# Values of a window-attention kernel made in 64x64 quadrants, copied by ScalarE, with 54-column weights

### Which function is being tuned?

```python
def block(x):                                   # (32, 56, 56, 48)
    win = window_partition(roll(layer_norm(x))) # (-1, 49, 48)
    q, k, v = split(win @ qkv_w + qkv_b)        # 6 heads of 8
    attn = (q * 8 ** -0.5) @ k.T + rel_bias     # + shift mask in blocks one and three
    out = softmax(attn) @ v
    x = x + roll_back(window_reverse(out @ proj_w + proj_b))
    return x + gelu(layer_norm(x) @ fc1 + b1) @ fc2 + b2
```

### What does the change do?

`value` makes each image's V from that image's 48 rows alone, so the operands take one of four 64 x 64 parts of the array (two row halves by two column halves). Image i lands in bank i of pA, on the partition side i for even windows and on the other side for odd ones. The scores of odd windows change sides in the same way, and `select` gets a second form for them. The copy into V3 moves from VectorE, two instructions, to ScalarE, four instructions, at the head of its iteration. V3 holds 2 x 27 = 54 columns a head instead of 64. `value` now also waits for lo_done, which was waited for ahead of var2 before.

The diff, cut to its core (left out: how columns of parameters and constants are laid out for the 27-column halves, and `select` with its second form):

```diff
+VB = HC + HP
+VW = 2 * VB
-        wv = sb("wv", [R, NPH, 2, C])
+        wv = sb("wv", [R, NPH, C])
-        V3 = sb("V3", [M2, 4, 2 * P, HP, HI])
+        V3 = sb("V3", [M2, 4, 2 * P, HP, VW])
...
+            def evac_v(j):                      # ScalarE
+                act.wait_ge(v_mm, gv(j, 1, 1))
+                if j.before(1):
+                    act.wait_ge(lined, 1)
+                for side in range(2):
+                    for odd in range(2):
+                        r, i = HI * side, side ^ odd
+                        src = strided(pA[r:r + N, i, C * J * odd:C * J * odd + 1], [[HC, 2 * J], [D, HP], [1, D]])
+                        dst = strided(V3[r:r + N, j.mod(4), 2 * J * odd, 0, VB * i:VB * i + 1],
+                                      [[HP * VW, 2 * J], [VW + D, HP], [1, D]])
+                        last = act.activation(dst, src, ACT.Copy)
+                last.then_inc(v_done, 1)
...
             def iteration(a, b, c, d, e, f):    # ScalarE
+                if b:
+                    evac_v(b)
                 if e:
                     square(e, ctr2_mm, pB, sq2, sq2_done)
...
-            def evac_v(j):                      # VectorE
-                dve.wait_ge(v_mm, gv(j, 1, 1))
-                for i in range(2):
-                    r = HI * i
-                    src = strided(pA[r:r + N, 0, 0:1], [[HC, 2 * P], [D, HP], [1, D]])
-                    dst = strided(V3[r:r + N, j.mod(4), 0, 0, 32 * i:32 * i + 1], [[HP * HI, 2 * P], [HI + D, HP], [1, D]])
-                    last = dve.tensor_copy(dst, src)
-                last.then_inc(v_done, 1)
...
                 if b:
-                    evac_v(b)
                     maxima(b, 0, c)
...
             def scores1(j, k, c):               # scores2 in the same way
                 for q in range(4):
                     for i in range(2):
-                        last = mm(pS[HI * i:HI * i + N, q, S1:S1 + WN].rearrange("p (h n) -> p h n", n=N),
+                        side = HI * (i ^ (k & 1))
+                        last = mm(pS[side:side + N, q, S1:S1 + WN].rearrange("p (h n) -> p h n", n=N),
...
             def values(j):
-                                last = mm(pA[HI * hh:HI * hh + HI, wh, N * k:N * (k + 1)],
-                                          V3[:, j.mod(4), 2 * (J * wh + k) + hh, h, :],
+                                last = mm(pA[HI * hh:HI * hh + VW, wh, N * k:N * (k + 1)],
+                                          V3[:, j.mod(4), 2 * (J * (k & 1) + (J * wh + k) // 2) + hh, h, :],
                                           E[:, j.mod(2), k, 2 * wh + hh, h, :], start=(h == 0), stop=(h == HP - 1))
...
             def value(j):
                 t = j.t
-                for w in range(P):
-                    x = strided(xn1[:, w, 0, 0:1], [[1, N]])
-                    for i in range(2):
-                        last = mm(pA[HI * i:HI * i + N, 0, C * w:C * (w + 1)], x, wv[:, t, i], start=True, stop=True)
+                ready()
+                for m in range(J):
+                    for odd in range(2):
+                        w, o = 2 * m + odd, C * (J * odd + m)
+                        for i in range(2):
+                            r, side = HI * i, HI * (i ^ odd)
+                            x = strided(xn1[r:r + C, w, 0, 0:1], [[1, N]])
+                            last = mm(pA[side:side + N, i, o:o + C], x, wv[r:r + C, t], start=True, stop=True)
                 last.then_inc(v_mm, 1)
...
             def iteration(a, b, c, d, e, f):    # TensorE
                     if c:
                         pe.wait_ge(qm_done, gv(c, 2, 1))
+                    if e:
+                        pe.wait_ge(lo_done, gv(e, 1, 1))
                     value(b)
...
                     if c:
                         pe.wait_ge(qm_done, gv(c, 2, 2))
-                    pe.wait_ge(lo_done, gv(e, 1, 1))
                     var2(e)
```

More of the change, by code:

```diff
@@ L122, in build @@
         stackr = sb("stackr", [128, 128], fp32r)
-        select = sb("select", [M2, 2 * N])
+        select = sb("select", [M2, 2, 2 * N])
         spread = sb("spread", [128, 128])
@@ L198, in build @@
         zeroed = sem("zeroed")
+        lined = sem("lined")
         const_in = sem("const_in")
@@ L239, in headcol @@
         def headcol(t, j, v, o=0):
-            heads = [q // 2 if j == BV else q % 2 for q in range(4)]
-            return [(cols[32 * q:32 * q + HC, t, j:j + 1],
-                     v[o + HC * hh:o + HC * hh + HC].rearrange("(c a) -> c a", a=1)) for q, hh in enumerate(heads)]
+            rows = [(HI * hh + VB * i if j == BV else HI * i + 32 * hh, hh) for i in range(2) for hh in range(2)]
+            return [(cols[r:r + HC, t, j:j + 1], v[o + HC * hh:o + HC * hh + HC].rearrange("(c a) -> c a", a=1))
+                    for r, hh in rows]
         par = []
@@ L251, in build @@
                         par.append((tile[r:r + C, t, 32 * hh:32 * hh + HC], wqkv[:, o:o + HC]))
-                    at, o = HI * hh + r // 2, 2 * C + HC * hh
+                    at, o = HI * hh + (VB if r else 0), 2 * C + HC * hh
                     par.append((wvh[0:C, t, at:at + HC], wqkv[:, o:o + HC]))
@@ L269, in build @@
                   (headmask[:, :], A["headmask"]), (minus[:, :], A["minus"]), (kcol[:, :], A["kcol"]),
-                  (stack[:, :], A["stack"]), (select[:, :], A["select"]), (spread[:, :], A["spread"]),
+                  (stack[:, :], A["stack"]), (select[:, :, :], A["select"]), (spread[:, :], A["spread"]),
                   (regions[0:N, :, :], A["regions"]), (regions[HI:M2, :, :], A["regions"])]
@@ L643, in _ @@
                     chain(last)
-            chain(dve.memset(pA[:, 0, :], 0.0))
+            chain(dve.memset(pA[:, :, :], 0.0))
             dve.wait_ge(bias_mm, NPH)
@@ L668, in _ @@
                 dve.tensor_copy(wk[:, t], m[0:R, HI:2 * HI])
-                for i, r in enumerate((0, HI)):
-                    dve.tensor_copy(wv[r:r + C, t, i], m[r:r + C, 2 * HI:2 * HI + C])
+                dve.tensor_copy(wv[:, t], m[0:R, 2 * HI:2 * HI + C])
                 last = dve.tensor_copy(w1[:, t], m[0:R, 2 * HI + C:2 * HI + C + HID])
@@ L680, in _ @@
                 for i in range(2):
-                    r, o = HI * i, 32 * i + HC + h
-                    last = dve.memset(strided(V3[r:r + N, 0, 0, h, o:o + 1], [[HP * HI, 4 * 2 * P]]), 1.0)
-            chain(last)
+                    for odd in range(2):
+                        r, o = HI * i, VB * (i ^ odd) + HC + h
+                        last = dve.memset(strided(V3[r:r + N, 0, 2 * J * odd, h, o:o + 1],
+                                                  [[2 * P * HP * VW, 4], [HP * VW, 2 * J]]), 1.0)
+            last.then_inc(lined, 1)
             def maxima(j, k, c):
@@ L890, in maxima_across @@
                 for k in range(2):
-                    last = mm(pA[:, 0, 2 * N * k:2 * N * (k + 1)], mx[:, 2 * half + k, :], select[:, :],
+                    last = mm(pA[:, 0, 2 * N * k:2 * N * (k + 1)], mx[:, 2 * half + k, :], select[:, k, :],
                               start=True, stop=True)
@@ L949, in scores2 @@
                     for i in range(2):
-                        last = mm(pS[HI * i:HI * i + N, q, S2:S2 + WN].rearrange("p (h n) -> p h n", n=N),
+                        side = HI * (i ^ (k & 1))
+                        last = mm(pS[side:side + N, q, S2:S2 + WN].rearrange("p (h n) -> p h n", n=N),
                                   KT[32 * q:32 * q + HC + HP, j.mod(4), k, i, :],
@@ L1184, in constants @@
     spread = np.zeros((128, 128), np.float32)
-    select = np.zeros((M2, 2 * N), np.float32)
+    select = np.zeros((M2, 2, 2 * N), np.float32)
     for r in (0, HI):
@@ L1189, in constants @@
     for q in range(4):
-        spread[32 * q + HC, 32 * q + HC + HP:32 * q + 32] = 1.0
+        rv = HI * (q // 2) + VB * (q % 2)
+        spread[HI * (q // 2) + HC, HI * (q // 2) + VW:HI * (q // 2) + HI] = 0.5
         for h in range(HP):
@@ L1194, in constants @@
             headmask[32 * q + HC + h, h] = 1.0
-            spread[32 * q + HC + h, 32 * q + D * h:32 * q + D * (h + 1)] = 1.0
-            spread[32 * q + HC + h, 32 * q + HC + h] = 1.0
+            spread[rv + HC + h, rv + D * h:rv + D * (h + 1)] = 1.0
+            spread[rv + HC + h, rv + HC + h] = 1.0
     for r, m in ((0, 0), (HI, N)):
-        select[r:r + N, m:m + N] = np.eye(N)
+        select[r:r + N, 0, m:m + N] = np.eye(N)
+        select[r:r + N, 1, N - m:2 * N - m] = np.eye(N)
     stack = np.zeros((128, 128), np.float32)
```

### Where does the old version spend its time?

How to read it: one execution, slowest core, us unless ns; L and a number is a source line. 1 busy time by engine, 2 the same in 40 slices (tenths; PEclk the granted TensorE clock), 3 DMA queues, 4 the chain that set the end, 5 groups by cost and what they waited for, 6 DMA issues and landing times.

```text
span 7557.8 us, 329797 instructions
## 1 busy us (share of the span) xinstructions
PE 7211.2 (95%) x144058; PEld 5157.4 (68%) x144058; DVE 3710.5 (49%) x7474; ACT 4087.5 (54%) x6145; POOL 2232.9 (30%) x2070
## 2 busy tenths in 40 slices
PE   6879999999999999999999999999999999999997
PEld 4866666666666666666666666676666666666664
DVE  5145555555555554444444444445555555455544
ACT  0025555655565656555655565565656565555550
POOL 4013333333333333333333333333333333333320
PEclk9999999999999999999999999999999999999995
DMA  7000000000000000000000000000000000000007
GB/s 240 1 15 22 24 22 24 22 23 22 24 22 23 22 23 22 23 23 22 22 23 23 23 22 23 23 22 23 22 23 22 24 22 23 22 23 22 23 17 224
DMA packets 287571, 243.57 MB, mean 32 GB/s; under 512 B 42174, under 2 KB 281760, under 8 KB 285856
## 3 DMA queue, kind: packets, MB, share of 16 engines
q1 hardware_dynamic: 241506, 179.61, 8.8%
q10 hardware_dynamic: 36414, 19.95, 0.9%
q0 software_dynamic: 8192, 22.49, 0.9%
HBM read 112.73 MB, written 109.18 MB: 29 GB/s over the span
## 4 chain that ended last, share of the span: by engine, by line
PE 84%; DVE 9%; issue 3%; DMA 3%; ACT 0%; POOL 0%; SPq 0%; POOLq 0%; DVEq 0%; ACTq 0%
PE pA L970 15%; PE pS L928 10%; PE pA L891 7%; PE pS L941 7%; DVE V L717 5%; PE pB L1027 5%; PE pA L1019 4%; PE pB L1010 4%; PE pB L1048 4%; PE pB L1067 4%; PE pS L950 4%; PE pA L897 3%; DVE x L759 3%; PE pA L987 3%; PE pB L979 3%
## 5 line engine op out<-in xcount | busy, mean ns | idle before, releaser
L439 POOL TENSOR_TENSOR Kbd<-KT,headmask 128x588 f32<-128x588 f32 x768 | 895.6, 1166 | 3621.3 <-DVE KT L703 3621.3
L692 DVE TENSOR_REDUCE mx<-pS 113x12 f32<-113x588 f32 x1536 | 1180.9, 769 | 1087.8 <-PE pS L950 1071.6
L499 ACT ACTIVATE E<-pS 113x588 f32<-113x588 f32 x1536 | 1008.3, 656 | 634.7 <-DVE mx L692 604.5
L928 PE MATMUL pS<-bias,stackr 128*128 128x296 f32 x6096 | 1333.7, 341 | 3.5 <-ACT E L499 3.3
L483 ACT ACTIVATE sq<-pB 112x392 f32<-112x392 f32 x768 | 379.7, 494 | 1674.3 <-PE pB L979 1674.2
L439 POOL TENSOR_TENSOR Qbd<-Qt,headmask 128x588 f32<-128x588 f32 x768 | 896.0, 1167 | 1208.2 <-DVE Qt L697 1208.2
L970 PEld LDWEIGHTS pA<-E,V 113*64 113x64 f32 x36864 | 1110.4, 138 | 110.7 <-issue 110.6
L970 PE MATMUL pA<-E,V 113*64 113x49 f32 x36864 | 1158.8, 223 | 0.8 <-ACT va L488 0.8
L928 PEld LDWEIGHTS pS<-bias,stackr 128*128 128x128 f32 x6096 | 931.9, 189 | 327.2 <-issue 160.7
L941 PE MATMUL pS<-Kbd,Qt 24*49 24x147 f32 x24576 | 765.2, 304 | 0.0
L950 PE MATMUL pS<-Qbd,KT 27*49 27x147 f32 x24576 | 707.1, 285 | 0.0
(11 more groups left out here) (126 smaller groups left out, 9758.8 us busy)
## 6 DMA issues: line engine op xcount, KB each, us to landing
xin<-xT SPq DMA_DIRECT2D x384, 98.0 KB, 2.0
xT<-xout SPq DMA_DIRECT2D x384, 98.0 KB, 1.9
xin<-xT SPq DMA_DIRECT2D x384, 73.5 KB, 1.9
xT<-xout SPq DMA_DIRECT2D x384, 73.5 KB, 1.8
xT<-cm POOLq DMA_DIRECT2D x128, 171.5 KB, 3.8
cm<-xT SPq DMA_DIRECT2D x128, 171.5 KB, 3.4
tm<-in_x SPq DMA_DIRECT2D x128, 147.0 KB
out<-tm ACTq DMA_DIRECT2D x128, 147.0 KB
```

Source lines behind the costliest of these rows:

```text
L439: return pool.tensor_tensor(y, x, m, ALU.mult)
L499: act.activation(e, s, ACT.Exp).then_inc(exp_done, 1)
L692: dve.tensor_reduce(m, s, AX.X, ALU.max).then_inc(mx_done, 1)
L928: mm(pS[:, q, S1:S1 + 2 * SW], stackr[:, :], rows, start=True, stop=False)
```

### How fast was the old version?

| what | us |
|---|---|
| time, median of 3 | 7548.97 (7547.27 to 7554.15) |
| the profiled execution | 7559.47 |
| its span | 7557.8 |
| TensorE matmuls busy | 7211.2 (95%) |
| VectorE busy | 3710.5 (49%) |
| ScalarE busy | 4087.5 (54%) |
| GpSimd busy | 2232.9 (30%) |
| mean granted TensorE clock | 0.985 of full speed |

### Faster or slower?

Faster: a run takes 3.9% less time than it did.

| what | before | after |
|---|---|---|
| time, median, us | 7551.56 (4 runs, 7547.27 to 7572.51) | 7263.77 (4 runs, 7254.98 to 7270.53) |
| span of the profiled execution | 7557.8 | 7268.8 |
| TensorE matmuls busy | 7211.2 | 6856.6 |
| VectorE busy | 3710.5 | 3317.7 |
| ScalarE busy | 4087.5 | 4498.1 |

The ratio is 0.9611, with a 95% interval of 0.9598 to 0.9624: 288 us less, 0.75 us for each of the 384 steps. The clock is nearly the same on both sides (0.985 and 0.983).

A forecast was written before the change was run, and what follows sets the result against it. The prediction took TensorE, busy for 95% of the span, to bound the loop. Gains of 92, 12 and 77 us summed to 0.47 us a step, 180 us, giving 7370 us, range 7290 to 7455.

The forecast's parts named there:

- Step one: After center2: with V copied by ScalarE the wait goes, but center1 comes only 0.24 us a step earlier, 92 us.
- Step two: Value block: quadrants could cut a third of 0.95 us, but project then waits for xout; gain 0.03 us, 12 us.
- Step three: Attention-times-values block: weights of 54 columns instead of 64 shorten its 96 passes by 0.20 us a step, 77 us.
- The way to slower: Value block: quadrant passes cost 70.7 ns busy like center's, block grows 1.3 us a step, about 7870 us; chance 0.03.

### Why was the prediction wrong?

The direction was right, and so were the two places where time was to be won. Both large terms were too small: 92 us for the end of the wait for V, where 142 were measured, and 77 us for the narrower weights, where 167 were. So the forecast was 180 us instead of 288. The first term also rested on a path that stopped one block too early.

**The main cause.** Two parts of the change add up to all of it. The copy of V moved to ScalarE, alone, took 1.88% off (7422.38 us). The narrower stationary operand of the attention-times-values block, 54 instead of 64 columns, alone, took 2.21% off (7401.31 us). Together, without the quadrants, they gave 7255.05 us, a ratio of 0.9590, where the two single ratios multiply to 0.9595; the full change has 0.9611.

Four blocks of TensorE follow one another here: center2; maxima_across, which writes into the PSUM tile pA and so waits until V has been copied out of it; center1, which waits for ScalarE's square; and var2, which waits until VectorE's add_maxima has read the result of maxima_across.

**Step one, the wait for V: mis-sized, 0.24 us a step forecast, 142 us or 0.37 us measured.** The forecast took the idle time in front of maxima_across, 0.31 us a step, and cut it to 0.24 (92 us), because center1 behind it has to wait for ScalarE's square. The wait did go, from 117.7 to 0.0 us. Three things were wrong in the size.
- The cut followed the wrong branch. Center1 does hang on the square, and in the unshifted block it came only 0.15 us earlier (1.42 us after center2's start before, 1.27 with the copy on ScalarE), less than the 0.24 us forecast. But the block behind it, var2, does not hang on center1. It hangs on VectorE's add_maxima, which waits for maxima_across, so the wait for V ran on to it past the square. Var2 started 2.03 us after center2 before and 1.73 us after.
- The step that was read lies in the one block without shifted windows. In the other two blocks the residual takes three VectorE instructions instead of two, the copy of V ends later, and the same stretch shrank from 2.15 to 1.73 us.
- The idle time is counted from the modelled end of the matmuls before it. Where nothing waits, maxima_across starts 0.49 us after center2's block of 0.56 us has started, so 0.07 us before that end. A shown wait of 0.36 us was a loss of 0.43 us.

**What the forecast didn't see: VectorE was late too.** The copy took 1.14 us of VectorE's time ahead of the maximum, an instruction of VectorE that stands before add_maxima. With the copy on ScalarE and idle work of nearly the same length in its place on VectorE (1.18 us where the copy had 1.15), the time was 7510.62 us, 40 us under the kernel before instead of 142, although maxima_across no longer waited for V. Idle work of 0.93 us instead cost only 14 us (7436.44 against 7422.38 us). So the wait for V alone was worth about 0.1 us a step, and the rest of the 0.37 us came only because VectorE was free as well. The starts say the same: in the shifted blocks the late maxima_across held add_maxima back to 1.64 us after center2, VectorE alone would have held it to 1.50 us, and with neither in the way it started at 1.21 us.

**Step two, the quadrants: right in kind.** The forecast said that a shorter value block becomes a wait of project for xout, worth 12 us. The value block's busy time fell by 151.8 us, project's wait grew from 3.0 to 168.1 us, and the kernel with everything but the quadrants took 7255.05 us, the same within the intervals. The 12 us can't be seen; the interval of either ratio is 20 to 26 us wide.

**Step three, the narrower weights: mis-sized, 0.20 us a step forecast, 167 us or 0.43 us measured with this part alone.** The forecast chose between two readings. One was an interpolation of busy time per pass, 31.4 ns with 64 columns loaded and 29.7 ns with 49, which gave 0.11 us; the other, time in proportion to the columns loaded, gave 0.47 us and lay close. What spoils the first is this. Each block's busy time holds one tail of about 0.21 us, the length of its last pass. Over the 96 passes of `values` that tail adds 2.2 ns a pass, over the 32 of `value` 6.5 ns. The blocks in the timeline, before:

```profile
3601.46 0.94 PE L1019 MATMUL pA<-wv,xn 112*49 112x48 f32 x32
...
3608.89 2.88 PEld L970 LDWEIGHTS pA<-E,V 113*64 113x64 f32 x96 [0.28 <-issue]
3608.90 3.01 PE L970 MATMUL pA<-E,V 113*64 113x49 f32 x96
```

And after, where `value` takes 0.55 us:

```profile
3614.44 2.48 PEld L981 LDWEIGHTS pA<-E,V 113*54 113x54 f32 x96 [0.29 <-issue]
3614.44 2.61 PE L981 MATMUL pA<-E,V 113*54 113x49 f32 x96
```

The tail taken out, as (block less tail) / (passes less one):

| passes | tiles side by side | columns loaded | ns a pass | ns a pass and tile |
|---|---|---|---|---|
| attention times values, before | 2 | 64 | (3010 - 210) / 95 = 29.5 | 59.0 |
| attention times values, after | 2 | 54 | (2610 - 210) / 95 = 25.3 | 50.6 |
| value, before | 2 | 49 | (940 - 210) / 31 = 23.5 | 47.0 |
| value, after | 4 | 49 | (550 - 210) / 31 = 11.0 | 44.0 |

The three rows with two tiles lie on a line of 0.42 ns a pass for each column loaded (4.2 ns for the ten columns from 64 to 54, 1.8 ns for the five from 54 to 49 where the line has 2.1), and 96 passes x 10 columns x 0.42 ns is 0.40 us a step. The last row counts the starts of the matmuls; the loads of the quadrants began 0.16 us ahead of them. All of this stood in the trace before: 29.5 less 23.5 over 15 columns is 0.40 ns.

The Trainium skill (TensorE: Matmul & The Clock Gate, section "LDWEIGHTS (loading the stationary operand)") puts a load at its columns / 1.2 ns, whatever its rows. By that an estimate gives 53.3 ns for 64 columns, 45.0 for 54 and 40.8 for 49; the measured times for a pass and tile are 59.0, 50.6 and 47.0 ns, so the slope agrees and about 6 ns come on top.

**The columns loaded, not those moving, set the pace.** With 39 instead of 49 columns moving through each pass, the time was 7274.56 us and the block's busy time 1001.9 us, against 1005.1 to 1012.8 us in three kernels with 49. A fixed floor for issuing a pass would explain that as well, but not the other rows: ten loaded columns changed the pass by 4.2 ns, and the quadrant passes came every 11.0 ns. The weight loads fill nearly the whole block, 2.88 of 3.01 us with 64 columns and 2.48 of 2.61 us with 54. But a column loaded is also a row of the output, and no run changes one without the other: that it is the load itself is argued from its records, not shown. The Trainium skill (the same page, section "Back-to-back issue gap") has an issue floor of about 25 ns for 1 to 64 moving columns; by it the 25.3 ns of the packed passes would be that floor. The quadrant passes at 11.0 ns, with 48 moving columns, lie below it, and the measurement decides.

**The way to slower didn't occur.** It had the quadrant passes cost 70.7 ns of busy time each, as center's passes do. They cost 17.3 ns (213.0 us over 12288 passes), 11.0 without the tail. Center's passes move 196 columns and these 48, and center's tail falls on 8 passes; no run tells the two apart.

### What carries over to other kernels?

When a wait is about to be removed, follow each consumer behind it to the next point where all branches meet, and ask at that point what else ends at the same moment: here the engine that did the copy was itself late, nearly as late as the matmul that waited for it. Look at one step of every kind of block, since the wait differed by half between them, and at more than one step of each, since one in seven ran otherwise. For matmuls with few moving columns, as here, count the loaded columns for each tile before the moving ones, and take a block's tail out before dividing by its passes; and a block that only covers another engine's work is not worth shortening.

### What did the runs show of the hardware?

- Passes that load 64, 54 and 49 columns in two column halves came every 29.5, 25.3 and 23.5 ns at a granted clock near full speed (2.4 GHz); four 64 x 64 tiles halved that to 11.0 ns. Taking ten of 49 moving columns away changed the block by no more than kernels with all 49 differ among themselves (1001.9 us against 1005.1 to 1012.8).
- ScalarE's copy out of PSUM took 331 ns for 49 x 192 elements and 486 ns for 49 x 384, VectorE's 555 ns for 49 x 384. Two ScalarE copies of the larger size held it 0.98 us a step, four of the smaller 1.12 us.
- Var2 loaded its weights 0.11 us after the end of the VectorE instruction it waited for (3611.89 to 3612.00 in the kernel after), and center1 its own 0.11 us after the end of ScalarE's square (6005.47 to 6005.58 with the copy on ScalarE alone), 0.21 us in one step of seven (3611.44 to 3611.65). Center1's first matmul started 0.14 us after the square's end; the forecast had counted 0.05.
